# A graph kernel's first node stage: row sums of squares in ScalarE, row scaling in VectorE, no centred copy

**Profiler page.** How to read it: one execution, slowest core, us unless ns; L and a number is a source line. 1 busy time by engine, 2 the same in 40 slices (tenths; PEclk the granted TensorE clock), 3 DMA queues, 4 the chain that set the end, 5 groups by cost and what they waited for, 6 DMA issues and landing times. The chain is left out here.

```text
span 2272.4 us, 57898 instructions
## 1 busy us (share of the span) xinstructions
PE 1612.8 (71%) x16123; PEld 1383.4 (61%) x16123; DVE 1602.1 (71%) x5837; ACT 859.4 (38%) x3189; POOL 1610.7 (71%) x1364
## 2 busy tenths in 40 slices
PE   3686766666666666666676640039999999998998
PEld 2464766665666666666665540028999999984453
DVE  6976766666666666666666646958999999994554
ACT  3665323322233223222332224633333333335664
POOL 5787688888888888888888878457777777742232
PEclk9868555555555555555555555559999999999999
DMA  3666644444444444444444425654444544416664
GB/s 98 235 229 218 150 90 84 94 89 83 87 92 86 89 89 89 89 88 88 84 94 83 83 20 152 223 170 127 123 124 126 126 125 124 123 51 165 183 189 142
DMA packets 342555, 273.13 MB, mean 120 GB/s; under 512 B 144824, under 2 KB 273504, under 8 KB 342474
## 3 DMA queue, kind: packets, MB, share of 16 engines
q1 hardware_dynamic: 259028, 233.22, 34.6%
q0 software_dynamic: 81536, 38.61, 14.7%
q10 hardware_dynamic: 1910, 0.37, 0.1%
HBM read 206.69 MB, written 65.34 MB: 120 GB/s over the span
## 5 line engine op out<-in xcount | busy, mean ns | idle before, releaser
L1263 POOL DMA_INDIRECT x<-e_sums,e_to x392 | 630.9, 1609 | 139.2 <-issue 118.9
L1500 PE MATMUL bank<-e_window,e_onehot 128*128 128x64 f32 x2352 | 527.0, 423 | 169.8 <-DVE e_onehot L1288 153.0
L1500 PEld LDWEIGHTS bank<-e_window,e_onehot 128*128 128x128 f32 x2352 | 509.1, 331 | 188.3 <-issue 107.8
L909 POOL DMA_INDIRECT e_near_source<-h,e_near_ids x392 | 395.1, 1008 | 130.4 <-issue 90.8
L1238 POOL DMA_INDIRECT e_ends<-wh,e_ids x296 | 289.0, 976 | 90.9 <-issue 86.9
L1548 PE MATMUL bank<-e_parts,e_same 128*128 128x64 bf16 x2940 | 173.6, 241 | 220.5 <-DVE e_parts L1357 220.5
L1548 PEld LDWEIGHTS bank<-e_parts,e_same 128*128 128x128 bf16 x2940 | 165.5, 131 | 237.0 <-issue 237.0
L1019 PE MATMUL bank<-e_near_to_edge,e_near_window 128*64 128x128 f32 x2352 | 153.8, 281 | 162.8 <-DMA e_near_window<-h 162.8
L1019 PEld LDWEIGHTS bank<-e_near_to_edge,e_near_window 128*64 128x64 f32 x2352 | 130.3, 140 | 168.9 <-DVE e_near_to_edge L930 163.3
L1281 DVE COPY e_ids<-edge_i 128x8 int32 (+1 forms) x98 | 17.7, 183 | 296.1 <-DMA e_ends<-wh,e_ids 295.2
L1305 DVE SCALAR_TENSOR_TENSOR e_same<-e_owners,e_ef,bank 128x512 bf16<-128x512 f32 (+3 forms) x392 | 191.5, 545 | 7.1 <-DVE e_ef L1296 4.4
(11 more groups left out here) (174 smaller groups left out, 3362.3 us busy)
## 6 DMA issues: line engine op xcount, KB each, us to landing
e_window<-wh SPq DMA_DIRECT2D x392, 96.0 KB
e_near_window<-h SPq DMA_DIRECT2D x392, 96.0 KB
e_owners<-ends SPq DMA_DIRECT2D x98, 256.0 KB, 3.0
n_x<-x SPq DMA_DIRECT2D x98, 256.0 KB, 2.8
n_x<-in_x_dram SPq DMA_DIRECT2D x49, 256.0 KB, 2.8
wh<-n_wh SPq DMA_DIRECT2D x49, 256.0 KB, 2.0
x<-n_x SPq DMA_DIRECT2D x49, 256.0 KB, 2.2
e_rel<-rel SPq DMA_DIRECT2D x98, 128.0 KB, 3.2
```

What stands on the lines that cost most here:

```text
L909: pool.indirect_dma_start(out=t.source[s][:, j, :], out_offset=None, in_=tabs["h1"], in_offset=bass.IndirectOffsetOnAxis(ap=t.ids[s][:, j: ...
L1263: pool.indirect_dma_start(out=added_tab, out_offset=bass.IndirectOffsetOnAxis(ap=t.to[s][:, j:j + 1], axis=0), in_=t.sums[s][:, j, :], in_ ...
L1500: last = nc.tensor.matmul(bank[FIND_BANKS[s]][:, j * D:(j + 1) * D], onehot, window, start=w == 0, stop=w == WK - 1)
```

**Starting point.**

| | before |
|---|---|
| median of 3 runs | 2273.48 us (2272.03 to 2275.43) |
| profiled execution: time | 2274.95 us |
| its span | 2272.4 us |
| mean granted TensorE clock | 0.693 of full |
| busy over the span: TensorE, VectorE, ScalarE, GpSimd | 71%, 71%, 38%, 71% |

**Task.**

```python
def _layernorm(x, axis=-1, eps=1e-05):
    m = jnp.mean(x, axis=axis, keepdims=True)
    v = jnp.var(x, axis=axis, keepdims=True)
    return (x - m) / jnp.sqrt(v + eps)
...
h = jnp.maximum(_layernorm(x), 0.0)
...
Wh = h @ W + b            # first layer, node part
...
x = x + scale * (coeff[0] * prop_pos + coeff[1] * prop_neg + coeff[2] * Wh)
```

**Patch.** The node stage gets a norm of its own. VectorE makes the negated mean. ScalarE squares each of the eight rows of `x` with it as the bias, and gives the row's sum through `accum_out`; the squares themselves go into `h` and are overwritten. VectorE scales each of the eight rows, `(x - mean) * rstd`, without clipping, and ScalarE clips while it copies the turned tile. GpSimd keeps its gathers and waits only for the means.

```diff
+class RowNorm:
+    def dve_less(self, dve, s, k):
+        dve.wait_ge(self.total_ready, count(s, k))
+        self.nc.vector.tensor_scalar(self.less[s][:], self.total[s][:], -1.0 / D, None, ALU.mult).then_inc(self.less_ready, 1)
+    def act_squares(self, act, s, k, turned):
+        act.wait_ge(self.less_ready, count(s, k))
+        if began(k):
+            act.wait_ge(turned, count(s, k, SLOTS))
+        for r in range(R):
+            self.nc.scalar.activation(self.h[s][:, r, :], rows(self.x[s][:])[:, r, :], ACT.Square, bias=self.less[s][:, r:r + 1],
+                                      accum_out=self.ssq[s][:, r:r + 1]).then_inc(self.ssq_ready, 1)
+    def act_std(self, act, s, k):
+        act.wait_ge(self.ssq_ready, R * count(s, k))
+        self.nc.scalar.activation(self.std[s][:], self.ssq[s][:], ACT.Sqrt, bias=self.c["eps_ln"][:, 0:1],
+                                  scale=1.0 / D).then_inc(self.std_ready, 1)
+    def dve_h(self, dve, s, k):
+        dve.wait_ge(self.rstd_ready, count(s, k))
+        for r in range(R):
+            last = self.nc.vector.tensor_scalar(self.h[s][:, r, :], rows(self.x[s][:])[:, r, :], self.less[s][:, r:r + 1],
+                                                self.rstd[s][:, r:r + 1], ALU.add, ALU.mult)
+        last.then_inc(self.h_ready, 1)
...
-        rounds_of_blocks(dve, [(-2, squares), (0, mean), (-6, add_x), (-2, normed)])
+        rounds_of_blocks(dve, [(0, less), (-6, add_x), (-2, normed)])
...
-            ln.pool_centre(pool, n % SLOTS, n // SLOTS)
+            pool.wait_ge(ln.less_ready, n + 1)
...
-            nc.scalar.copy(hT[s][:], turn_bank[s % 2][:]).then_inc(hT_ready, 1)
+            nc.scalar.activation(hT[s][:], turn_bank[s % 2][:], ACT.Relu).then_inc(hT_ready, 1)
...
-        rounds_of_blocks(act, [(-3, copy_hT), (-2, lambda s, k: ln.act_std(act, s, k)),
-                               (-1, lambda s, k: ln.act_square(act, s, k)), (-5, copy_wh), (-2, normed)])
+        rounds_of_blocks(act, [(-3, copy_hT), (-1, lambda s, k: ln.act_squares(act, s, k, turned)),
+                               (-1, lambda s, k: ln.act_std(act, s, k)), (-5, copy_wh)])
...
-            pe.wait_ge(ln.h_act_ready, count(s, k))
```

More of the change, by code:

```diff
@@ L548, in dve_h, with __init__, dve_total, dve_rstd @@
                                             ALU.max, ALU.mult).then_inc(self.h_ready, 1)
+class RowNorm:
+    def __init__(self, nc, c, slots, h):
+        self.nc, self.c, self.h = nc, c, h
+        self.x = slots.bufs("x", [P, R * D])
+        self.total, self.less, self.ssq, self.std, self.rstd = (
+            slots.bufs(n, [P, R]) for n in ("total", "less", "ssq", "std", "rstd"))
+        self.x_in = slots.sems("x_in")
+        self.total_ready, self.less_ready, self.ssq_ready, self.std_ready, self.rstd_ready, self.h_ready = (
+            slots.sem(n) for n in ("total_ready", "less_ready", "ssq_ready", "std_ready", "rstd_ready", "h_ready"))
+    def dve_total(self, dve, s, k):
+        dve.wait_ge(self.x_in[s], 16 * (k + 1))
+        self.nc.vector.tensor_reduce(self.total[s][:], rows(self.x[s][:]), AX.X, ALU.add).then_inc(self.total_ready, 1)
+    def dve_less(self, dve, s, k):
[12 more added lines that the diff above has]
+                                  scale=1.0 / D).then_inc(self.std_ready, 1)
+    def dve_rstd(self, dve, s, k):
+        dve.wait_ge(self.std_ready, count(s, k))
+        self.nc.vector.reciprocal(self.rstd[s][:], self.std[s][:]).then_inc(self.rstd_ready, 1)
+    def dve_h(self, dve, s, k):
[4 more added lines that the diff above has]
+        last.then_inc(self.h_ready, 1)
@@ L551, in node_phase0 @@
 def node_phase0(nc, c, tabs, x, slots):
     h, hT, wh, x1 = (slots.bufs(n, [P, R * D]) for n in ("h", "hT", "wh", "x1"))
-    ln = LayerNorm(nc, c, slots, [rows(a[:]) for a in h])
+    ln = RowNorm(nc, c, slots, [rows(a[:]) for a in h])
     stored = slots.sems("stored")
@@ L557, in node_phase0 @@
         slots.sem(n) for n in ("turned", "hT_ready", "wh_done", "wh_ready", "x1_ready"))
-    ln.h_act_ready = slots.sem("h_act_ready")
-    SPLIT = R // 2 + 1
     pads_stored = slots.sem("pads_stored")
@@ L590, in vector, with less @@
     def vector(dve):
-        def mean(s, k):
+        def less(s, k):
             ln.dve_total(dve, s, k)
-            ln.dve_mean(dve, s, k)
-        def squares(s, k):
-            ln.dve_squares(dve, s, k)
+            ln.dve_less(dve, s, k)
         def normed(s, k):
-            if began(k):
-                dve.wait_ge(turned, count(s, k, SLOTS))
             ln.dve_rstd(dve, s, k)
-            ln.dve_h_of(dve, s, k, SPLIT)
+            ln.dve_h(dve, s, k)
         def add_x(s, k):
```

**Effect.**

| | before | after |
|---|---|---|
| median (6 runs of each) | 2274.74 us | 2296.63 us |
| its runs | 2272.03 to 2278.77 us | 2295.5 to 2298.51 us |
| span of the profiled execution | 2272.4 us | 2294.3 us |
| mean granted TensorE clock | 0.693 | 0.681 |
| ScalarE busy, whole span | 859.4 us | 931.9 us |

A forecast was written before the change was run, and what follows sets the result against it. ScalarE was to bound the first node stage: 3.2 us plus eight reads at 0.12 us, 4.2 us a block against about 3.5, so 0.7 us on 49 blocks, 34 us more: 2305 us, range 2264 to 2342.

The forecast's parts named there:

- ScalarE's new sum: First node stage: copies, root and squares 3.2 us a block, plus eight accumulator reads at 0.12 us, 4.2 us.
- The pace before: First node stage before the change: 3.61 us a block at half clock, 3.33 at nearly full, mean about 3.5.
- VectorE: First node stage: eight scalings at 0.15 to 0.2 us each leave VectorE near 3 us a block.
- The way to the other side: First node stage: sums nearly free, ScalarE 3.2 us, about 0.25 us won a block, 2261 us; faster given 0.20.
- TensorE's clock: First node stage: TensorE no longer fills its time, may keep the full clock; ScalarE's pace does not depend on it.
- GpSimd: First node stage: centring leaves GpSimd, which has room in any case; neither it nor VectorE (16.9 of 20 us) is full.
- The gain of about 1 us at the end of the stage: End of the first node stage: the last gathers on GpSimd come about 1 us earlier.

The follow-up runs named there:

- second profile: The changed kernel run once more with nothing edited, beside the kernel before: 2297.07 us, ratio to before 1.0096.

**Why the prediction was right, and which terms were off.**

The prediction gave 2305 us (2264 to 2342), slower; the kernel took 2296.63 us, 22 us more than before. The main cause is the one it named: ScalarE, which had had room, became the engine that sets the pace of the first node stage. Eight row squares, each followed by a read of the accumulator, replace one square and three scaled rows, and ScalarE is busy 137.4 of 140 us. With the reads alone left out the kernel took 2278.8 us, where the kernel before took 2276.9 us beside it; with one more square and read in each block it took 2309.4 us; with VectorE's eight scalings cut to one it still took 2293.3 us.

- **ScalarE's new sum.** Predicted: 3.2 us a block for the copies, the root and the squares, plus eight reads at 0.12 us, 4.2 us. Measured: 3.95 us of its own work (a block of the kernel with one scaling, where ScalarE never waits), 4.04 us a block. The 3.2 us holds: with reads and VectorE's scalings both cut, a block took 3.19 us at the full clock. The read was mis-sized: it costs 0.09 us of start-to-start time (0.33 against 0.24 us), near the 0.08 us of VectorE's own read, which the prediction had taken as its lower bound.
- **A stated rule beside it.** The Trainium skill ("ScalarE: Activation LUTs", section "What ACT_TABLE_LOAD costs") gives an activation with a pointer bias 280 ns and 0.833 ns an element, with about 93 ns of overlap between neighbours; for 64 elements an estimate by it is 333 ns long and 240 ns from start to start. The trace agrees: the squares are 0.33 to 0.34 us long, and with the reads left out eight take 2.01 us, 0.24 us from start to start. With a read between them the step is 0.33 us, as if the overlap were gone.
- **The pace before.** Predicted: a mean of about 3.5 us, between 3.61 us read at the half clock and 3.33 us read at nearly the full clock. Measured between 60 and 200 us: 3.62 us. The full clock did not always bring the shorter block: between 80 and 100 us, at a granted 0.97, ScalarE's 38 instructions, 7 to a block, make 3.68 us. So a block grew by 0.42 us and not 0.7 us, 21 us on 49 blocks and not 34. The read's 8 x 0.03 = 0.24 us and the old pace's 0.12 us made the growth smaller, and the wait for the turned tile, 4.04 - 3.95 = 0.09 us, made it a little larger.
- **VectorE.** Predicted: 0.15 to 0.2 us a scaling and about 3 us a block. Measured: eight take 1.88 us, about 0.22 us from start to start, and a block costs VectorE 3.6 us. This did not move the result much, since ScalarE was slower still; together with TensorE's half clock it held the turned tile back by about 0.15 us in many blocks, and cutting the scalings to one won 3 to 6 us.
- **The way to the other side.** Predicted: if the sums cost next to nothing, 3.2 us a block and 2261 us. Measured with the reads left out: 3.67 us and 2278.8 us. The step that failed in it is VectorE's sum: at 3.6 us a block VectorE took over, and at the half clock TensorE, busy 19.5 of 20 us, with it. Only with the scalings cut as well did the kernel reach 2257.4 us.
- **TensorE's clock.** Predicted: it may keep the full clock, and ScalarE's pace does not depend on it. The first half did not come: between 60 and 200 us the mean matmul went from 0.216 to 0.269 us and the granted clock from 0.74 to 0.65 (0.55 in a second profile), though TensorE had more time for a block. The second half held but for the small wait: a block at the full clock took 3.96 us, blocks at the half clock 3.96 and 4.10 us in turn.
- **GpSimd.** Predicted: room in any case, and VectorE not full; the sum puts no gain to taking the centring away. Measured: its busy time falls by 66 us, and no gain shows in the time. But the centring had cost VectorE something, which the prediction did not see: VectorE's scaling of five rows took 0.49 us clear of GpSimd's centred copy and up to 1.32 us beside it, longer the more the two overlapped, and 0.75 us or more in 19 of the 39 blocks between 60 and 200 us. Between 60 and 80 us VectorE was busy 19.56 of 20 us. What this was worth no run took apart. The gain of about 1 us at the end of the stage did not show, as the last stores now come well after GpSimd's last gather of the stage.

The rows of the kernel before for the last point, a centred copy beside the scaling and one clear of it, and the windows from 60 to 100 us (PE, PEld, DVE, ACT, POOL busy, clock, DMA share, GB/s):

```profile
100.25 1.05 POOL L508 TENSOR_TENSOR n_xc<-n_x,n_mean 128x512 f32<-128x512 f32 x1
100.44 1.22 DVE L540 SCALAR_TENSOR_TENSOR n_h<-n_xc,n_rstd 128x320 f32<-128x320 f32 x1
...
172.09 1.26 POOL L508 TENSOR_TENSOR n_xc<-n_x,n_mean 128x512 f32<-128x512 f32 x1
...
173.62 0.49 DVE L540 SCALAR_TENSOR_TENSOR n_h<-n_xc,n_rstd 128x320 f32<-128x320 f32 x1
```

```profile
60.00:80.00 20.00, 11.92 (x76) 8.42 (x75) 19.56 (x35) 14.53 (x41) 16.50 (x16) 1.00 0.71 247
80.00:100.00 20.00, 10.86 (x68) 7.80 (x68) 17.88 (x33) 13.32 (x38) 15.16 (x14) 0.97 0.64 218
```

**What to carry to other kernels.**

When a reduction is moved into an engine as a by-product of short instructions, count the instructions: start-to-start time of one (0.24 us for 64 numbers a row here) and the read that follows each (0.09 us), times the rows, and add them to that engine's other work in the stage. Work taken from an engine that waits wins nothing by itself, and the same count must be made for every other engine that gets one instruction per row; here, with no sums read at all, VectorE's eight scalings still kept the kernel at 2278.8 us, no faster than before. A kernel with the suspected cost removed, and one with it added once more, show together whether the engine's own work sets the pace.

**What the runs showed of the hardware that was not expected.**

ScalarE's read of its accumulator is 0.19 us long in the trace but costs 0.09 us of the engine's time, as it overlaps the neighbouring activations. One VectorE scaling of a whole 128 x 512 tile took 0.55 us, and eight of 128 x 64 took 1.88 us. VectorE's scaling of five rows in the kernel before grew from 0.49 us to as much as 1.32 us where GpSimd's centred copy ran at the same time.

In the first profile after, the granted clock reads 1.00 from the start to beyond 80 us, while up to about 83 us matmuls run at the length that they have at 0.50. A row of the windows and one of the timeline:

```profile
60.00:70.00 10.00, 9.23 (x33) 1.00 0.59 191
```

```profile
62.83 1.11 PE L692 MATMUL bank<-ident,n_h 128*128 128x128 f32 x4
```

The same four turns take 1.11 us at 103.31 us, where the clock reads 0.50, and 0.66 us at 87.02 us. So in the first tens of microseconds of this stage the length of a matmul told the level, 1.2 of 2.4 GHz, and the column of the clock did not. The mean of 0.65 between 60 and 200 us is too high for that reason: with 23 of the 140 us counted at 0.50 it would be 0.57, an estimate, near the 0.55 of the second profile. Why the column read so was not tried. Why TensorE was at the half clock more often after the change than before, with fewer matmuls in the same time, also stays open; the time hangs on it by less than 0.1 us a block.
